# Three groups' loads issued by GpSimd, and the last pair addition ahead of VectorE's last division

## Chip, cores and metric
The kernel runs on one core of a Trainium2 chip. The metric is the device time of one execution in microseconds (us); the figure for the kernel before is the median of three runs.

## The reference, cut to what matters
An input of 8 batches x 1024 tokens x 512 features is layer-normed; from the normed rows an attention with 16 heads of 32 features is computed whose weights come from a hyperbolic distance between q and k, plus an FFN with int4-rounded weights and a low-rank part; both are added to the input.

```python
def _L0_attn_ref(x, Wq, Wk, Wv, Wo):
    q, k, v = (split_heads(x @ W.T) for W in (Wq, Wk, Wv))
    diff_sq = jnp.maximum(q_norm_sq + k_norm_sq - 2.0 * qk, 0.0)
    denom = jnp.maximum((1.0 - q_norm_sq) * (1.0 - k_norm_sq), 1e-06)
    cosh_arg = jnp.maximum(1.0 + 2.0 * diff_sq / denom, 1.0)
    attn = jax.nn.softmax(-jnp.arccosh(cosh_arg), axis=-1)
    return jnp.einsum('bhnm,bhmd->bhnd', attn, v) @ Wo.T   # heads joined
x = x + _L0_attn_ref(xn, Wq, Wk, Wv, Wo) + _L0_ffn_ref(xn, kernel, bias, a, b)
```

## The kernel before
Tokens are cut into 64 tiles of 128 rows (n for making q, k, v and the FFN, o for the output). The attention runs in 64 periods p. One period is one batch, one group of four heads and one half (512) of the queries; the keys of the batch come in eight blocks, called quads q, so there are 512 quads in all. A period has 16 steps k (s = 16 p + k); a step makes the distances of one pair of heads. The work on a quad passes through four engines: TensorE makes the distances in PSUM (L225, tile pU), ScalarE squares them (L529), VectorE subtracts and clamps (`clamp`, L866), ScalarE takes the root (`sinh`, L535), TensorE sums root times V (`sum_v`, L237, tile pO), VectorE adds two quads (`add_pair`, L871), and TensorE sums the pair over keys (`sum_one`, L253, tile pZ). In the last eight periods VectorE makes the squares of steps 7 and 15 itself (`square`, L849 and L851). Everything else is put between these steps by `behind(p, k)` on each engine; each engine works its own list in order and waits at semaphores.

The sums of a period go to HBM (`store_att`: att_d and z_d, L1092 and L1093). For a block of 512 tokens VectorE later inverts the sums of the weights (`invert_z`, L800), SyncE stores the inverses to rz_d (`store_rz`, L1147), and loads att_d and the broadcast inverses again as shares. A division then multiplies the two (L793), rounds to 16 bits (L794) and takes the rest (L795); TensorE multiplies both by Wo (L305, `output`).

The last eight output tiles are treated apart, in the order 56, 57, 60, 61, 62, 63, 58, 59. For tiles 60 to 63 (block 15), three of the four head groups are complete one pair of periods before the end. Their sums are loaded by `load_three` (L1163) into raw3 and rzb3, which lie in the tile xts, and GpSimd divides them in `divide_three` (L1026; the helper `ratio`, L1020 to L1024) into ah3 and al3, which lie in the tile Wv. The fourth group is divided straight from PSUM by `divide_last` (L819 to L825). TensorE does the nine products of the three groups of tile 60 at step 12 of the last period, those of tile 61 at steps 13 and 14, those of 62 and 63 behind the loop; the remaining three products of each tile come at the end. Tiles 56 and 57 are divided by VectorE (`divide(56)`), tiles 58 and 59 by GpSimd (`divide_two`, L1032; raw2 and rzb2 lie in Wq, the result in the tile Wkl).

SyncE issues all loads and stores of the loop from one list. In period 62 it loads the inputs of `invert_z` for three groups at step 9 (L1143, 24 KB), issues the 16 small copies of `pass_kv` (L1112, L1114) at step 12, and behind them, at step 13, the store of the inverses and `load_three`. VectorE inverts them at step 12 of period 62. In period 63, `spread_kv` at step 3 waits on VectorE for the small copies.

Of the kernel before, what the change touches and what calls it, by code (L numbers as in the profile page):

```python
# [10 lines left out]
B, N, DM, H = 8, 1024, 512, 16  # L11
HD = DM // H
P = 128
T = B * N
KC = DM // P
G4 = P // HD
NT = T // P
JC = N // P
HALF = 512
BLK = 512  # L20
TPB = BLK // P
NB = T // BLK
# [14 lines left out]
PERIODS = B * KC * 2  # L37
# [35 lines left out]
def fast(nc, io, scale, flags, v_d, res_d):  # L73
# [5 lines left out]
    with ExitStack() as ctx:  # L79
# [6 lines left out]
        def sem(name):  # L86
            return ctx.enter_context(nc.semaphore("s_" + name))
# [88 lines left out]
        divided, res_loaded, out_stored = sem("divided"), [sem("res_loaded0"), sem("res_loaded1")], [sem("out_stored0"), sem("out_stored1")]  # L176

        kv_spread, res_last_loaded = sem("kv_spread"), sem("res_last_loaded")
        raw2_loaded, raw3_loaded = sem("raw2_loaded"), sem("raw3_loaded")
        two_divided, three_divided, last_divided = sem("two_divided"), sem("three_divided"), sem("last_divided")  # L180
        flag_reduced, flag_shared = sem("flag_reduced"), sem("flag_shared")
        pool = Count(sem("pool"))
# [454 lines left out]
        def vector_program():  # L637
# [150 lines left out]
            def divide(n):  # L788

                v.wait_ge(raw_loaded, (n // 2 + 1) * 5 * 16)  # L790
                if n:
                    v.wait_ge(made["o"], n)
                v.wait_ge(dve.sem, dve.up(v.tensor_tensor(raw[:, :, :], raw[:, :, :], rzb[:, :, :], ALU.mult)))  # L793
                v.wait_ge(dve.sem, dve.up(v.tensor_copy(ah[:, :, :], raw[:, :, :])))  # L794
                v.tensor_tensor(al[:, :, :], raw[:, :, :], ah[:, :, :], ALU.subtract).then_inc(divided, 1)  # L795
# [66 lines left out]
            def clamp(q):  # L862
                cols = slice(0, 2 * HALF if 2 * q + 1 in by_vector else 4 * HALF)
                wait_squared(v, 2 * q)
                wait_squared(v, 2 * q + 1)
                v.tensor_scalar(root[:, q % RING, cols], root[:, q % RING, cols], CS * CS, CS * CS, ALU.max, ALU.subtract).then_inc(clamped, 1)  # L866
# [121 lines left out]
                    add_pair((s - 7) // 2)  # L988
            add_pair(QUADS - 3)
            clamp(QUADS - 1)  # L990
            divide(56)
            add_pair(QUADS - 1)
            divide_last()
            take_last(56, pU[:, 0:HALF])
            take_last(57, pU[:, HALF:2 * HALF])
# [9 lines left out]
        def gpsimd_program():  # L1005
            g = nc.gpsimd

            def add_bias(n):
                t = xt[n // 2 % 3][:, n % 2, :]
                g.wait_ge(xn_done, n + 1)  # L1010
                if n >= LEAD:
                    g.wait_ge(featT_made[0], n + 1)
                g.tensor_tensor(t, t, bias_b[:, :], ALU.add).then_inc(xb_done, 1)  # L1013

            def square_qk(n, s):
                g.wait_ge(taken["qk"[s]], n + 1)
                g.wait_ge(summed, 2 * n + s)
                g.tensor_tensor(sqr[:, :], qk[:, s, :], qk[:, s, :], ALU.mult).then_inc(squared_qk, 1)  # L1018

            def ratio(of, by, hi, lo):  # L1020

                g.wait_ge(pool.sem, pool.up(g.tensor_tensor(of, of, by, ALU.mult)))
                g.wait_ge(pool.sem, pool.up(g.tensor_copy(hi, of)))
                return g.tensor_tensor(lo, of, hi, ALU.subtract)  # L1024

            def divide_three():  # L1026

                g.wait_ge(raw3_loaded, 5 * 16)
                g.wait_ge(made["v"], NT)
                ratio(raw3, rzb3, ah3[:, 0:KC - 1, :], al3[:, 0:KC - 1, :]).then_inc(three_divided, 1)  # L1030

            def divide_two():  # L1032

                g.wait_ge(raw2_loaded, 5 * 16)
                g.wait_ge(made["k"], NT)
                ratio(raw2, rzb2, ah2, al2).then_inc(two_divided, 1)

            def everywhere(dst, col, after):
                g.wait_ge(after, 1)
                g.partition_all_reduce(dst, top[:, col:col + 1], P, bass.bass_isa.ReduceOp.max).then_inc(shared, 1)  # L1040

            everywhere(scale[:, 0:1], 0, summed_w["q"])
            everywhere(scale[:, 1:2], 1, summed_w["k"])
            everywhere(scale[:, 2:3], 2, largest["v"])
            everywhere(top[:, 6:7], 5, largest["f"])
            everywhere(scale[:, 4:5], 4, summed_w["f"])
            g.wait_ge(bias_loaded, 16)
            for n in range(LEAD):
                add_bias(n)
            for n in range(LEAD, NT):  # L1050
                square_qk(n, 0)
                square_qk(n, 1)
                if n == LEAD + 1:
                    everywhere(scale[:, 3:4], 3, largest["o"])
                add_bias(n)
            g.wait_ge(flag_reduced, 1)
            g.partition_all_reduce(flag_all[:, 1:2], flag_all[:, 0:1], P, bass.bass_isa.ReduceOp.max).then_inc(flag_shared, 1)
            divide_three()
            divide_two()

        def sync_program():
# [74 lines left out]
            def load_z(blk, step, periods, rows=H):  # L1138
                sy.wait_ge(att_stored, 32 * periods)
                if step:  # L1140
                    sy.wait_ge(divisors, step)
                    sy.wait_ge(rz_stored, 16 * step)
                sy.dma_start(zc[0:rows * P // H, 0, :], flat(z_d, blk, rows)).then_inc(z_loaded, 16)  # L1143

            def store_rz(blk, step, rows=H):
# [3 lines left out]
            def load_shares(n, step, of, by, loaded):  # L1149

                blk, cols = n // TPB, slice(n % TPB // 2 * 2 * P, (n % TPB // 2 + 1) * 2 * P)
                sy.wait_ge(rz_stored, 16 * (step + 1))
                sy.dma_start(of, att_d[blk * DM:(blk + 1) * DM, cols].rearrange("(g p) n -> p g n", p=P)).then_inc(loaded, 16)
                for h in range(G4):
                    src = rz_d[blk * H:(blk + 1) * H, cols].rearrange("(g h) n -> h g n", h=G4)[h:h + 1].to_broadcast([HD, KC, 2 * P])
                    sy.dma_start(by[h * HD:(h + 1) * HD, :, :], src).then_inc(loaded, 16)

            def load_raw(n, step):
                if n:
                    sy.wait_ge(divided, n // 2)  # L1160
                load_shares(n, step, raw[:, :, :], rzb[:, :, :], raw_loaded)

            def load_three():  # L1163

                blk, groups = NB - 1, KC - 1
                sy.wait_ge(rz_stored, 16 * (NB - 1))
                sy.wait_ge(taken["f"], NT)
                sy.dma_start(raw3, att_d[blk * DM:blk * DM + groups * P, :].rearrange("(g p) n -> p g n", p=P)).then_inc(raw3_loaded, 16)
                for h in range(G4):
                    src = rz_d[blk * H:blk * H + groups * G4, :].rearrange("(g h) n -> h g n", h=G4)[h:h + 1].to_broadcast([HD, groups, BLK])  # L1170
                    sy.dma_start(rzb3[h * HD:(h + 1) * HD, :, :], src).then_inc(raw3_loaded, 16)

            def load_res_last():
                sy.wait_ge(f_stored, NT * 16)
# [27 lines left out]
            def behind(p, k):  # L1202
# [25 lines left out]
                    load_res_last()  # L1228
                if p == PERIODS - 2 and k == 9:
                    load_z(NB - 1, NB - 2, p, H - G4)  # L1230
                if p == PERIODS - 2 and k == 13:
                    store_rz(NB - 1, NB - 2, H - G4)
                    load_three()
                if p == PERIODS - 1:
                    if k == 4:
                        load_res(56)
# [238 lines left out]
```

## Time and profile before

| | us |
|---|---|
| median of 3 runs | 2332.36 |
| lowest and highest run | 2332.36, 2335.15 |
| the profiled execution | 2332.11 |
| its span in the trace | 2330.3 |
| TensorE busy | 2197.1 (94%) |
| VectorE busy | 2087.2 (90%) |
| ScalarE busy | 2076.7 (89%) |
| GpSimd busy | 312.6 (13%) |

The time of the profiled execution is 1.8 us longer than its span. All positions below are us from the span's start. An engine's timeline gives start and length of each instruction; the length of one that has begun and cannot reach a resource includes that time. Idle time in front of an instruction stands in brackets with the instruction or transfer that ended it.

### The profile page before, as it was taken

How to read it: one execution, taken by the hardware profiler on the slowest of the kernel's cores; microseconds unless marked ns; L12 is line 12 of the kernel's file. 1: busy time of each engine (PE TensorE's matmuls, PEld its weight loads, DVE VectorE, ACT ScalarE, POOL GpSimd, SP SyncE). 2: the span in 40 equal slices, each digit the busy share in tenths (PEclk: the TensorE clock that was granted, in tenths of full speed). 3: DMA queues.
4: the chain of work that ended last, by engine and by line, in shares of the span. 5: the costliest groups of instructions: out<-in, count | busy, mean ns of one | idle time of the engine just before them, and what ended most of it. 6: DMA issues, size and time to landing. Idle time of an engine off the chain costs nothing.

```text
span 2330.3 us, 45533 instructions
## 1 busy us (share of the span) xinstructions
PE 2197.1 (94%) x17416; PEld 867.3 (37%) x17416; DVE 2087.2 (90%) x2794; ACT 2076.7 (89%) x1909; POOL 312.6 (13%) x193
## 2 busy tenths in 40 slices
PE   6999999999999999999999999999999999988886
PEld 2433333333343333333343333343343433322222
DVE  7778889899999999999999999999999999889897
ACT  4379999999999999999999999999999999999992
POOL 0101111111111111111111111111111111100003
PEclk9999999999999999999999999999999999999998
DMA  4343342534545343455425354354344544334433
GB/s 154 121 134 110 99 114 78 140 116 124 145 136 144 101 131 104 141 139 142 132 80 151 107 150 130 115 151 110 109 135 144 137 125 111 100 107 100 128 100 97
DMA packets 355428, 285.04 MB, mean 122 GB/s; under 512 B 81132, under 2 KB 294252, under 8 KB 355208
## 3 DMA queue, kind: packets, MB, share of 16 engines
q1 hardware_dynamic: 355208, 282.10, 42.8%
q8 instruction: 139, 2.28, 0.4%
q14 instruction: 81, 0.66, 0.1%
HBM read 159.77 MB, written 121.36 MB: 121 GB/s over the span
## 4 chain that ended last, share of the span: by engine, by line
PE 57%; ACT 18%; issue 11%; DVE 10%; DMA 1%; SPq 1%; POOL 1%; ACTq 0%; DVEq 0%; POOLq 0%
PE pM L305 20%; PE pO L237 12%; PE pU L225 12%; ACT root L529 9%; ACT root L535 7%; PE pZ L253 7%; DVE root L871 3%; DVE root L866 2%; PE pM L295 2%; ACT qk L556 1%; PE pM L278 1%; DVE kx L739 1%; PE pO L305 1%; PE pM L281 1%; PE pU L305 1%
## 5 line engine op out<-in xcount | busy, mean ns | idle before, releaser
L529 ACT ACTIVATE root<-pU 128x1024 f32<-128x1024 f32 x1008 | 1020.7, 1044 | 97.0 <-PE pU L225 90.2
L535 ACT ACTIVATE root<-root 128x2048 f32<-128x2048 f32 x512 | 992.2, 1938 | 45.3 <-DVE root L866 45.3
L866 DVE TENSOR_SCALAR root<-root 128x2048 f32<-128x2048 f32 (+1 forms) x512 | 647.1, 1264 | 73.2 <-ACT root L529 72.7
L225 PE MATMUL pU<-QS,KS 100*128 100x512 f16 x2048 | 611.5, 382 | 47.8 <-ACT root L529 43.8
L871 DVE TENSOR_TENSOR root<-root 128x2048 f32<-128x2048 f32 x256 | 586.3, 2290 | 1.9 <-PE pO L237 1.8
L237 PE MATMUL pO<-root,VX 128*32 128x512 f32 x4096 | 546.9, 606 | 2.0 <-ACT root L535 2.0
L1018 POOL TENSOR_TENSOR sqr<-qk 128x512 f32<-128x512 f32 x112 | 207.4, 1852 | 998.8 <-ACT qk L556 912.8
L225 PEld LDWEIGHTS pU<-QS,KS 100*128 100x128 f16 x2048 | 175.2, 98 | 390.6 <-ACT root L529 144.4
L253 PE MATMUL pZ<-root,ones 128*32 128x512 f32 x2048 | 273.4, 606 | 41.1 <-DVE root L871 41.0
L237 PEld LDWEIGHTS pO<-root,VX 128*32 128x32 f32 x4096 | 107.9, 110 | 257.9 <-issue 231.3
L1013 POOL TENSOR_TENSOR xts<-xts,bias_b 128x512 f32<-128x512 f32 x64 | 83.0, 1298 | 699.0 <-PE pM L295 642.3
L305 PE MATMUL pM<-Wqh,xT 128*128 128x512 f16 x480 | 162.3, 382 | 2.5 <-DVE f_o L785 1.5
L305 PE MATMUL pM<-Wkh,xT 128*128 128x512 f16 x480 | 161.6, 379 | 1.1 <-DVE Wkl L657 1.1
L305 PE MATMUL pM<-Wfh,xT 128*128 128x512 f16 x480 | 157.0, 379 | 0.0
L305 PE MATMUL pM<-Wvh,xT 128*128 128x512 f16 x480 | 152.5, 379 | 0.8 <-DVE Wvl L657 0.7
L253 PEld LDWEIGHTS pZ<-root,ones 128*32 128x32 f32 x2048 | 64.3, 111 | 207.0 <-issue 136.3
L721 DVE TENSOR_REDUCE nrm<-sqr 128x16 f32<-128x512 f32 x128 | 86.9, 679 | 35.3 <-POOL sqr L1018 29.8
L305 PE MATMUL pM<-Wvl,xT 128*128 128x512 f16 x240 | 90.9, 379 | 0.0
L305 PE MATMUL pM<-Wfl,xT 128*128 128x512 f16 x240 | 90.8, 378 | 0.0
L305 PE MATMUL pM<-Wkl,xT 128*128 128x512 f16 x240 | 90.7, 378 | 0.0
L305 PE MATMUL pM<-Wql,xT 128*128 128x512 f16 x240 | 90.2, 378 | 0.0
L556 ACT ACTIVATE qk<-pM,scale 128x512 f32<-128x512 f32 x120 | 83.8, 699 | 6.7 <-PE pM L305 6.7
(228 smaller groups left out, 2205.4 us busy)
## 6 DMA issues: line engine op xcount, KB each, us to landing
v_d<-v_o SPq DMA_DIRECT2D x64, 264.0 KB, 2.1
k_d<-kx SPq DMA_DIRECT2D x64, 264.0 KB, 2.1
KT<-k_d SPq DMA_DIRECT2D x64, 264.0 KB
VX<-v_d SPq DMA_DIRECT2D x64, 264.0 KB
xts<-in_x SPq DMA_DIRECT2D x32, 512.0 KB, 4.2
res_d<-f_o SPq DMA_DIRECT2D x64, 256.0 KB, 3.9
QS<-qh_d SPq DMA_DIRECT2D x128, 128.0 KB
KS<-kh_d SPq DMA_DIRECT2D x128, 128.0 KB
```

Of the source, the lines that this page charges most:

```text
L225: mm = pe.matmul(pU[:, col:col + HALF], KS[i][:, h, j * P:(j + 1) * P], QS[i][:, h, half * HALF:(half + 1) * HALF], start=True, stop=True)
L237: mm = pe.matmul(pO[h * HD:(h + 1) * HD, :], VX[p // 2 % 2][:, j, h, 0:HD], root[:, q % RING, h * HALF:(h + 1) * HALF], start=j == 0, stop ...
L253: mm = pe.matmul(pZ[h * HD:(h + 1) * HD, :], ones[:, :], root[:, (q - 1) % RING, h * HALF:(h + 1) * HALF], start=j == 1, stop=False)
L305: mm = pe.matmul(m[:, :], lo(c) if a else hi(c), w[b][:, c, :], start=r == 0, stop=r == 3 * KC - 1)
L529: act.activation(root[:, q % RING, cols], pU[:, cols], ACT.Square).then_inc(squared, 1)
L535: act.activation(root[:, q % RING, :], root[:, q % RING, :], ACT.Sqrt).then_inc(rooted, 1)
L556: act.activation(qk[:, s, :], banks[b][:, :], ACT.Copy, scale=scale[:, IQ + s:IQ + s + 1]).then_inc(taken["qk"[s]], 1)
L721: v.tensor_reduce(nrm[:, s, :], sqr[:, :].rearrange("p (h d) -> p h d", h=H), AX.X, ALU.add).then_inc(summed, 1)
L866: v.tensor_scalar(root[:, q % RING, cols], root[:, q % RING, cols], CS * CS, CS * CS, ALU.max, ALU.subtract).then_inc(clamped, 1)
L871: v.tensor_tensor(root[:, (q - 1) % RING, :], root[:, (q - 1) % RING, :], root[:, q % RING, :], ALU.add).then_inc(pair_added, 1)
L1013: g.tensor_tensor(t, t, bias_b[:, :], ALU.add).then_inc(xb_done, 1)
L1018: g.tensor_tensor(sqr[:, :], qk[:, s, :], qk[:, s, :], ALU.mult).then_inc(squared_qk, 1)
```

## The change
`load_three` moves from SyncE's list to GpSimd's. There it stands ahead of `divide_three`. It first waits until the FFN tiles and the sums of periods up to 61 are stored, issues the load of raw3, waits for the inverses (VectorE), stores them itself (rz3_stored), waits for that store, and issues the four broadcast loads. On SyncE the store of these inverses and `load_three` at step 13 of period 62 are gone, and the counts of rz_stored are adapted. On VectorE, `add_pair(QUADS - 1)` now stands ahead of `divide(56)`. On GpSimd, `divide_two` waits in addition for `divide(56)`.

```diff
             clamp(QUADS - 1)
+            add_pair(QUADS - 1)
             divide(56)
-            add_pair(QUADS - 1)
             divide_last()
...
+            def load_three():
+                blk, groups = NB - 1, KC - 1
+                rows = rz_d[blk * H:blk * H + groups * G4, :]
+                g.wait_ge(made["f"], NT)
+                g.wait_ge(taken["f"], NT)
+                g.wait_ge(att_stored, 32 * (PERIODS - 2))
+                g.dma_start(raw3, att_d[...].rearrange("(g p) n -> p g n", p=P)).then_inc(raw3_loaded, 16)
+                g.wait_ge(divisors, NB - 1)
+                g.dma_start(rows.rearrange("r (q n) -> (r q) n", q=P // H), zc[0:P - P // KC, 1, :]).then_inc(rz3_stored, 16)
+                g.wait_ge(rz3_stored, 16)
+                for h in range(G4):
+                    g.dma_start(rzb3[h * HD:(h + 1) * HD, :, :], src).then_inc(raw3_loaded, 16)
...
                 g.wait_ge(made["k"], NT)
+                g.wait_ge(divided, NT // 2 - 3)
                 ratio(raw2, rzb2, ah2, al2).then_inc(two_divided, 1)
...
+            load_three()
             divide_three()
             divide_two()
...
-                    sy.wait_ge(rz_stored, 16 * step)
+                    sy.wait_ge(rz_stored, 16 * min(step, NB - 2))
+                if step == NB - 1:
+                    sy.wait_ge(rz3_stored, 16)
...
-                if p == PERIODS - 2 and k == 13:
-                    store_rz(NB - 1, NB - 2, H - G4)
-                    load_three()
```

## Rows read from the trace of the kernel before

**Rows 1.** Who waited for whom, 2180 to 2331: total us, times, longest.
```profile
ACT root L529 <- PE pU L225: 9.1, 4, 7.4
PE pM L305 <- POOL Wvl L1024: 6.2, 1, 6.2
```

**Rows 2.** SyncE's timeline in periods 62 and 63: start, us, line, transfer, count.
```profile
2246.91 0.34 SPq L1143 DMA_DIRECT2D zc<-z_d  x1
...
2252.25 3.64 SPq L1112 DMA_DIRECT2D KV<-kvh  x4
...
2263.25 0.44 SPq L1147 DMA_DIRECT2D rz_d<-zc  x1
...
2265.24 1.97 SPq L1171 DMA_DIRECT2D xts<-rz_d  x4
```

**Rows 3.** GpSimd's timeline, both divisions: start, us, line, operation.
```profile
2273.54 5.11 POOL L1022 TENSOR_TENSOR xts<-xts 128x1536 f32<-128x1536 f32 x1 [179.26 <-DMA xts<-rz_d]
2278.72 2.34 POOL L1023 CAST Wvh<-xts 128x1536 f16<-128x1536 f32 x1
2281.14 3.94 POOL L1024 TENSOR_TENSOR Wvl<-xts,Wvh 128x1536 f16<-128x1536 f32 x1
2294.71 3.73 POOL L1022 TENSOR_TENSOR Wqh<-Wqh,Wql 128x1024 f32<-128x1024 f32 x1 [9.63 <-DMA Wql<-rz_d]
2298.51 1.38 POOL L1023 CAST Wkl<-Wqh 128x1024 f16<-128x1024 f32 x1
2299.97 2.99 POOL L1024 TENSOR_TENSOR Wkl<-Wqh,Wkl 128x1024 f16<-128x1024 f32 x1
```

**Rows 4.** VectorE's timeline, period 62 to step 14 of period 63.
```profile
2234.12 0.69 DVE L794 CAST ah<-shares 128x1024 f16<-128x1024 f32 x1
...
2250.08 0.54 DVE L800 RECIPROCAL zc<-zc 96x64 f32<-96x64 f32 x1
...
2264.23 0.23 DVE L806 COPY kv<-KV 100x128 f16<-100x128 f16 x1 [2.39 <-DMA KV<-kvl]
...
2273.04 2.28 DVE L871 TENSOR_TENSOR root<-root 128x2048 f32<-128x2048 f32 x1
2275.24 4.50 DVE L866 TENSOR_SCALAR root<-root 128x2048 f32<-128x2048 f32 x1
2279.66 0.74 DVE L841 SCALAR_TENSOR_TENSOR res_i<-pM,scale,res_i 128x512 f32<-128x512 f32 x1
...
2282.06 5.17 DVE L871 TENSOR_TENSOR root<-root 128x2048 f32<-128x2048 f32 x1
2287.15 1.22 DVE L866 TENSOR_SCALAR root<-root 128x2048 f32<-128x2048 f32 x1
```

**Rows 5.** VectorE's timeline from step 15 of period 63.
```profile
2291.54 1.23 DVE L849 TENSOR_SCALAR root<-pU 128x1024 f32<-128x1024 f32 x1 [3.17 <-PE pU L225]
...
2296.14 2.86 DVE L866 TENSOR_SCALAR root<-root 128x1024 f32<-128x1024 f32 x1
2298.92 2.05 DVE L793 TENSOR_TENSOR shares<-shares 128x1024 f32<-128x1024 f32 x1
2301.00 2.50 DVE L794 CAST ah<-shares 128x1024 f16<-128x1024 f32 x1
2303.54 1.23 DVE L795 TENSOR_TENSOR al<-shares,ah 128x1024 f16<-128x1024 f32 x1
2304.68 2.29 DVE L871 TENSOR_TENSOR root<-root 128x2048 f32<-128x2048 f32 x1
2309.43 3.36 DVE L819 RECIPROCAL z_s<-pZ 128x512 f32<-128x512 f32 x1 [2.46 <-PE pZ L260]
```

**Rows 6.** TensorE's timeline, matmuls.
```profile
2278.40 0.60 PE L225 MATMUL pU<-QS,KS 100*128 100x512 f16 x2
2285.23 0.58 PE L305 MATMUL pM<-Woh,Wvh 128*128 128x512 f16 x1 [6.22 <-POOL Wvl L1024]
...
2307.03 1.94 PE L253 MATMUL pZ<-root,ones 128*32 128x512 f32 x8 [2.70 <-DVE root L871]
...
2322.50 0.38 PE L305 MATMUL pU<-Woh,Wkl 128*128 128x512 f16 x1
```

**Rows 7.** ScalarE's timeline, the last root.
```profile
2299.03 1.91 ACT L535 ACTIVATE root<-root 128x2048 f32<-128x2048 f32 x1 [4.38 <-DVE root L866]
```

More of the change, by code:

```diff
@@ L178, in fast @@
         kv_spread, res_last_loaded = sem("kv_spread"), sem("res_last_loaded")
-        raw2_loaded, raw3_loaded = sem("raw2_loaded"), sem("raw3_loaded")
+        raw2_loaded, raw3_loaded, rz3_stored = sem("raw2_loaded"), sem("raw3_loaded"), sem("rz3_stored")
         two_divided, three_divided, last_divided = sem("two_divided"), sem("three_divided"), sem("last_divided")
@@ L1024, in ratio @@
                 return g.tensor_tensor(lo, of, hi, ALU.subtract)
+            def load_three():
[4 more added lines that the diff above has]
+                g.wait_ge(att_stored, 32 * (PERIODS - 2))
+                g.dma_start(raw3, att_d[blk * DM:blk * DM + groups * P, :].rearrange("(g p) n -> p g n", p=P)).then_inc(raw3_loaded, 16)
+                g.wait_ge(divisors, NB - 1)
+                g.dma_start(rows.rearrange("r (q n) -> (r q) n", q=P // H), zc[0:P - P // KC, 1, :]).then_inc(rz3_stored, 16)
+                g.wait_ge(rz3_stored, 16)
+                for h in range(G4):
+                    src = rows.rearrange("(g h) n -> h g n", h=G4)[h:h + 1].to_broadcast([HD, groups, BLK])
+                    g.dma_start(rzb3[h * HD:(h + 1) * HD, :, :], src).then_inc(raw3_loaded, 16)
             def divide_three():
@@ L1151, in load_shares @@
                 blk, cols = n // TPB, slice(n % TPB // 2 * 2 * P, (n % TPB // 2 + 1) * 2 * P)
-                sy.wait_ge(rz_stored, 16 * (step + 1))
+                sy.wait_ge(rz_stored, 16 * min(step + 1, NB - 1))
                 sy.dma_start(of, att_d[blk * DM:(blk + 1) * DM, cols].rearrange("(g p) n -> p g n", p=P)).then_inc(loaded, 16)
@@ L1161, in load_raw @@
                 load_shares(n, step, raw[:, :, :], rzb[:, :, :], raw_loaded)
[L1163 to L1171, printed above, removed]
             def load_res_last():
```

## The prediction
> **What bounds the kernel now.** I read the list of waits of the last 150 us first, then the timelines of the five engines from period 62 on, side by side. In the loop all three large engines are nearly full; what this change can touch are the last 90 us. The waits name one stall: TensorE stands 6.2 us for GpSimd's first division, and because the distances of steps 14 and 15 are queued on TensorE behind those products, ScalarE then stands 7.4 us [rows 1]. Going back, that division starts only at 2273.54, when its broadcast inverses land [rows 3]. Their inputs were ready long before: the sums of period 61 are in HBM at 2246.91, the inverses are made by 2250.62 (2250.08 + 0.54) [rows 2, 4]. What lies between is SyncE's list: 16 small copies occupy it from 2252.25 until the store of the inverses at 2263.25; the loads are issued until 2267.21 and the last lands 6.3 us later [rows 2, 3]. The second thing to see is at the end of VectorE's list: the last pair addition stands behind the division of tiles 56 and 57 and starts at 2304.68, although its last input, ScalarE's last root, is ready at 2299.03 + 1.91 = 2300.94 [rows 5, 7]. TensorE waits for it and begins pZ at 2307.03 [rows 6].
>
> **A cost that moves with the change: the port.** GpSimd and VectorE block each other whole instructions at a time. The clamp that starts at 2275.24 ends at 2279.74, 1.1 us after GpSimd's multiplication ends at 2278.65; the pair addition of 2282.06 ends at 2287.23, 2.15 us after GpSimd's subtraction ends at 2285.08 [rows 3, 4]. An operation that reads PSUM in between took its normal 0.74 [rows 4]. The other way round, GpSimd's first multiplication starts at 2273.54 while VectorE's addition runs until 2275.32 [rows 3, 4], so alone it needs 2278.65 - 2275.32 = 3.33 us for 1536 columns. In the same way its cast needs 2281.06 - 2279.74 = 1.3, its subtraction 2285.08 less about 2282.1 = 2.95: 7.6 us in all that VectorE's two-input and fast SBUF operations cannot use. The second division, worked out likewise, needs 2.2 + 0.9 + 2.0 = 5.1 (two thirds of 7.6). VectorE lost 3.3 + 0.3 + 2.9 = 6.5 us to the first one, then stood 3.17 us for TensorE before its square at 2291.54 [rows 4, 5].
>
> **Part 1, loads from GpSimd.** Removed: one store and five loads from SyncE's list, about 4 us of issue (2263.25 to 2267.21) [rows 2]; what follows them there are residual loads that nobody waits for, so this is worth nothing. Added on GpSimd: six DMA issues. GpSimd has nothing else to do then: it idled 179 us [rows 3], and nothing is queued behind its new waits but the two divisions. The load of raw3 can go at 2246.9 and is done before the inverses exist. The store goes at 2250.7. No DMA from GpSimd is in this trace, so its issue is bounded: from below by SyncE's 0.49 us for one broadcast load (1.97 / 4); from above by one round of VectorE's work on the port per issue (a clamp and a pair addition, 1.2 + 2.3 = 3.5 us). I take 1.2, nearer to SyncE's row, since VectorE holds the port only part of the time. Store issue and landing 1.2 + 1.5 (SyncE's store at 2263.25 was landed before 2264.8), four loads 4.8, landing 4 (below the 6.3 of before, as raw3 has already landed and half the bytes are left): 2250.7 + 2.7 + 4.8 + 4 = 2262.2. Ends: 2250.7 + 0.5 + 1.5 + 2 + 3 = 2257.7, and 2250.7 + 5 x 3.5 + 1.5 + 6.3 = 2276.
>
> From 2262.2 the division ends near 2273, against TensorE's need for it at 2279.0 (2278.40 + 0.60) [rows 6]: 6 us of cover, the stall goes. Two things are late next. TensorE itself: behind 2279.0 it has 9 products, one pair of distances, 5 products and the pair for step 15, 18 matmuls of about 0.216 us, so the square of step 15 can start at 2282.9 at the earliest. VectorE: had there been neither its 3.17 us of waiting nor the 6.5 us of blocking, it would be ready for this square at 2291.54 - 3.17 - 6.5 = 2281.9. But the blocking is not removed, it is moved to 2262 to 2273, where VectorE is as full as before. It can be absorbed there only by VectorE's wait of 2.39 us for the small copies, which ends at 2264.23 [rows 4], and by the 0.7 us copy from PSUM beside it. So 2281.9 + 7.6 - 2.4 - 0.7 = 2286.4, plus 0.6 because a start at 2262.2 catches only part of that idle time: 2287.0. The gain of this part is 2291.54 - 2287.0 = 4.5 us, not the 6.2 or 7.4 of the waits. If GpSimd starts after 2264.3, the idle time is missed: 2289.1, a gain of 2.4. If blocking cost nothing, 2282.9: a gain of 8.6.
>
> The page "SBUF — State Buffer" of the Trainium skill, section "SBUF: two separate sides", speaks against this part: a DMA issued from GpSimd has its descriptors written by GpSimd through the port it shares with VectorE, and waits while VectorE runs a fast-mode operation. No row here shows such a DMA; by that rule each issue waits for at most the end of a clamp. The same page's exclusive lock is what the clamp of 4.50 us shows [rows 4]. "DMA: Bandwidth & Descriptors", section "Latency and other measured facts", has about 1 us to the first byte on this path against 0.6; by it the start would stay within 1 us of mine.
>
> **Parts 2 and 3, the end.** They belong together. Let S be the start of VectorE's square of step 15, 2291.54 before; TensorE ended at 2322.88 = S + 31.3 [rows 5, 6]. After the change, from S: square and product 2.4, addition of the pair before 2.2, end at 4.6. The half clamp took 2.86 because GpSimd's second division held the port [rows 3, 5]; that division now waits, so the clamp takes 0.6 (half of a 1.22 clamp), end 5.2. Last root 1.9: 7.1. VectorE idles for it, 1.9 us that were filled before: the price of the new order. Last pair addition 2.25: 9.35. The division of 56 and 57 then runs free, about 3.2 (1.2 + 0.69 + 1.23 with gaps) instead of 5.8 from 2298.92 to 2304.77: 12.6. TensorE meanwhile: pO until 8.4, nine products of tile 63 until 10.35, pZ until 11.7, so pZ is ready before VectorE is. Then VectorE's reciprocal, 3.36, to 16.0, and its product to 16.6. Tiles 56 and 57 on TensorE: 24 x 0.216 = 5.2, to 17.8. GpSimd's second division starts at 12.65 and now meets VectorE's last division: multiplication to 14.9, cast to 15.9, subtraction to 17.9. VectorE's cast waits for that from 16.6 to 17.9, then 0.4 + 0.65: last_divided at 19.0. TensorE stands 1.2 us for it, does 12 products (2.6) to 21.6, and the 24 of tiles 58 and 59 to 26.8; their division was ready at 17.9, 3.7 us of cover. 31.3 - 26.8 = 4.5 us gained; I take 4.4. The largest terms are 2.3 + 2.6 us of blocking that go and 5.8 us of division that leave the path to pZ; against them 1.9 of waiting for the root and 1.3 + 1.2 of new waits. Bounds: 2 if the second division meets as much resistance as before (8.3 us from 2294.71 to 2302.96) and TensorE runs at its lower clock after its pauses, as it did in pZ, 1.94 us for eight matmuls [rows 6]; 5.7 if the cast slips in ahead.
>
> **Sum.** 4.5 + 4.4 = 8.9 us. The profiled execution, 2332.11 with a span of 2330.3, would be 2323.2 with 2321.4; it lies 0.25 below the median 2332.36, so for the median: 2323.5 us, 0.38% less. About 0.2% (4.7 us) is what a measurement of this kernel can tell from no change.
>
> **The rivals.**
> *Blocking is hidden* (chance 0.14): ScalarE has its own slack, and GpSimd may find the port free oftener. Then only TensorE's 2282.9 binds: 8.6 + 4.4 = 13, 2319.3. Against: VectorE's list around 2262 has one gap only [rows 4].
> *GpSimd's DMAs collide with the small copies* (0.14): 768 KB of broadcast on the same engines just while SyncE's 16 copies run (2252 to 2263) [rows 2]. TensorE and VectorE wait for the last of them (2.39 us already). At some 3 us of traffic it costs 2 to 3 us: 2326.
> *GpSimd's issues are slow, the loads come no earlier* (0.12): at 3 to 3.5 us each the start is 2273 to 2276, the first part gives 0, only the tail stays: 2328. This is also the case of a change that does not do what it says.
> *Slower than before* (0.06): the same mechanism further on. If VectorE's hold on the port keeps each of the five issues behind the inverses waiting more than one round, the start slips past 2273.5. It eats the tail's 4.4 us from 2278 on, that is from (2278 - 2250.7 - 1.5 - 6.3) / 5 = 3.9 us an issue; at 6 us each it is 2288.5, 15.0 - 4.4 = 10.6 us slower, 2343. For it: no row shows an issue on GpSimd; against it: VectorE's rounds are 3.5 us and it lets go after each instruction.
> *Forecast* (0.54): 2321 to 2325.5.
>
> **How the numbers follow.** The range is 2319 to 2328.5: from the hidden blocking to the slow issues; outside are the slower case and the rim of the others. Faster by over 0.2% (below 2327.7): forecast, hidden blocking, the collision and a little of the slow issues, 0.80. Within 0.2%: 0.13. Slower by over 0.2%: 0.07.
>
> **What would show it.** Right: GpSimd's first multiplication starts at 2258 to 2264; no wait of TensorE for the tile Wvl; a clamp and a pair addition 2 to 3 us too long between 2262 and 2275, with ScalarE waiting 3 to 4 us for a clamp there; the square of step 15 near 2287; the half clamp at 0.6 us, the pair addition ahead of the division; pZ starting at full clock; GpSimd's second division some 12.7 us behind the square, and VectorE's last cast too long by about 1.3. Wrong: a first division that starts after 2266 (the issue cost), a longer wait for the small copies (collision), a tail from S to TensorE's end above 29 us.

## The result, and the profile after

The changed kernel takes 2326.96 us (median of 9 runs, 2323.95 to 2328.41) against 2332.36 (9 runs, 2331.58 to 2336.15): a ratio of 0.9971, 95% interval 0.9961 to 0.9981. Forecast were 2323.5 with a range of 2319 to 2328.5, and 8.9 us less; measured are 5.4 us less: inside the range, and 3.5 us short of the gain. In a second session it was 2325.74 (6 runs) against 2333.37 (18 runs), 0.9964 [0.9951, 0.9976]. The profiled execution took 2324.13 with a span of 2322.4; it was the second fastest of the nine, so its 8.0 us below the profiled execution of before are more than the typical gain.

GpSimd's timeline of the changed kernel; beside it stands [rows 3]:

```profile
2247.77 1.06 POOL L1034 DMA_DIRECT2D xts<-att_d  x1 [152.41 <-DMA z_d<-z_s]
2250.97 0.58 POOL L1036 DMA_DIRECT2D rz_d<-zc  x1 [2.14 <-DVE zc L800]
2254.73 2.53 POOL L1040 DMA_DIRECT2D xts<-rz_d  x4 [3.17 <-DMA rz_d<-zc]
2264.79 3.64 POOL L1022 TENSOR_TENSOR xts<-xts 128x1536 f32<-128x1536 f32 x1 [7.52 <-issue]
2268.49 3.40 POOL L1023 CAST Wvh<-xts 128x1536 f16<-128x1536 f32 x1
2271.97 3.96 POOL L1024 TENSOR_TENSOR Wvl<-xts,Wvh 128x1536 f16<-128x1536 f32 x1
2300.23 2.35 POOL L1022 TENSOR_TENSOR Wqh<-Wqh,Wql 128x1024 f32<-128x1024 f32 x1 [24.30 <-DVE al L795]
```

The first division starts 8.7 us earlier, at 2264.79 where it was 2273.54 [rows 3]. Its multiplication did not start at once after the loads: their four issues are over at 2257.26, the landing takes 3.9 to 4.5 us from each issue, so the last is in near 2261, and the rest of the 7.52 us is charged to no other engine.

VectorE's timeline of the changed kernel; beside it stand [rows 4, 5]:

```profile
2263.77 0.23 DVE L806 COPY kv<-KV 100x128 f16<-100x128 f16 x1 [1.90 <-DMA KV<-kvl]
...
2265.65 4.92 DVE L871 TENSOR_TENSOR root<-root 128x2048 f32<-128x2048 f32 x1
2270.49 2.48 DVE L866 TENSOR_SCALAR root<-root 128x2048 f32<-128x2048 f32 x1
2272.90 1.21 DVE L849 TENSOR_SCALAR root<-pU 128x1024 f32<-128x1024 f32 x1
2274.14 2.88 DVE L851 SCALAR_TENSOR_TENSOR root<-root 128x1024 f32<-128x1024 f32 x1
...
2277.54 0.68 DVE L860 COPY z_s<-pZ 128x512 f32<-128x512 f32 x1
...
2282.51 0.55 DVE L800 RECIPROCAL zc<-zc 128x64 f32<-128x64 f32 x1 [0.29 <-DMA zc<-z_d]
...
2287.39 1.22 DVE L849 TENSOR_SCALAR root<-pU 128x1024 f32<-128x1024 f32 x1
...
2291.98 0.69 DVE L866 TENSOR_SCALAR root<-root 128x1024 f32<-128x1024 f32 x1
2294.65 2.29 DVE L871 TENSOR_TENSOR root<-root 128x2048 f32<-128x2048 f32 x1 [1.98 <-ACT root L535]
2296.86 1.22 DVE L793 TENSOR_TENSOR shares<-shares 128x1024 f32<-128x1024 f32 x1
...
2304.09 2.08 DVE L824 CAST Wvh<-o_s 128x512 f16<-128x512 f32 x1
```

The blocking has moved as forecast: an addition, a clamp and a product (4.92, 2.48, 2.88) lose 2.63 + 1.26 + 1.65 = 5.5 us at 2265 to 2277 against their normal 2.29, 1.22 and 1.23. The square of step 15 starts at 2287.39 (forecast 2287.0, before 2291.54 [rows 5]). Behind it the half clamp takes 0.69, VectorE idles 1.98 us for the last root, and the last cast takes 2.08 where it took 0.43 in the kernel before (2313.55).

The waits of the changed kernel from 2180 on (total, times, longest) and two lines of TensorE's timeline; beside them stand [rows 1, 6]:

```profile
ACT root L535 <- DVE root L866: 6.8, 5, 2.7
ACT root L529 <- PE pU L225: 3.3, 5, 0.9
DVE root L871 <- ACT root L535: 2.0, 1, 2.0
PE pM L305 <- DVE Wvl L825: 1.5, 1, 1.5
```

```profile
2306.95 0.39 PE L305 MATMUL pM<-Woh,Wvh 128*128 128x512 f16 x1 [1.48 <-DVE Wvl L825]
...
2314.52 0.38 PE L305 MATMUL pU<-Woh,Wkl 128*128 128x512 f16 x1
```

TensorE's 6.2 us for GpSimd are gone, and so are ScalarE's 7.4. In their place stand waits for clamps, for the last root and for VectorE's last division. TensorE ends at 2314.90. The stall had cost TensorE more than its 6.2 us: the nine products behind it ran at a granted clock of 0.50, 0.43 us apart instead of 0.22. In the kernel before they end where this pair begins:

```profile
2289.02 0.97 PE L225 MATMUL pU<-QS,KS 100*128 100x512 f16 x2
```

From 2285.23 [rows 6] that is 3.8 us, against 1.95 in the changed kernel (2282.77 to 2284.72, granted clock 1.00).

**A yardstick for all profiles.** Whole executions are displaced against each other before the change can act: VectorE's copy for `spread_kv` (L806), the last event that all the kernels share ahead of the square, starts between 2262.55 and 2269.94 in the fourteen profiles of this study. So each profile is read from that copy, A. S is the start of the square of step 15, E the end of TensorE's last matmul. Each row of S, E and A is one profile; A itself ends a wait of 1.8 to 2.4 us for the small copies, so some tenths in S - A say nothing. The medians carry the displacement as scatter of 1 to 2 us. "Before" of a row is the median of the kernel before in the same session.

| kernel | S - A | E - S | E - A | median, before | ratio [95%] |
|---|---|---|---|---|---|
| before | 27.3 | 31.3 | 58.6 | 2332.36 | |
| changed | 23.6 | 27.5 | 51.1 | 2326.96, 2332.36 | 0.9971 [0.9961, 0.9981] |
| after_again | 25.4 | 27.5 | 52.9 | 2325.74, 2333.37 | 0.9964 [0.9951, 0.9976] |
| config_early | 24.8 | 27.5 | 52.3 | 2325.76, 2333.37 | 0.9970 [0.9957, 0.9983] |
| tail_only | 27.4 | 27.5 | 54.9 | 2328.74, 2333.37 | 0.9982 [0.9972, 0.9991] |
| loads_only | 23.4 | 25.3 | 48.6 | 2323.50, 2333.37 | 0.9960 [0.9946, 0.9974] |
| wait_only | 27.5 | 25.3 | 52.8 | 2326.61, 2332.24 | 0.9978 [0.9969, 0.9988] |
| loads_wait | 23.4 | 25.3 | 48.7 | 2324.67, 2332.24 | 0.9966 [0.9954, 0.9978] |
| small_division | 19.2 | 27.5 | 46.7 | 2320.96, 2332.24 | 0.9949 [0.9934, 0.9964] |
| chunks | 22.3 | 25.3 | 47.5 | 2321.30, 2332.24 | 0.9955 [0.9939, 0.9970] |
| order_only | 27.6 | 29.0 | 56.6 | 2330.30, 2332.50 | 0.9992 [0.9981, 1.0003] |
| chunks_early | 21.3 | 25.3 | 46.5 | 2322.59, 2332.50 | 0.9961 [0.9947, 0.9976] |
| fine_early | 21.7 | 25.3 | 46.9 | 2326.67, 2332.50 | 0.9975 [0.9963, 0.9987] |
| invert_later | 23.2 | 27.5 | 50.7 | 2325.58, 2331.29 | 0.9975 [0.9965, 0.9986] |

### The profile page after: what moved, and what is told of

The parts are those of the page before. It is cut to its first block, busy times and chain, and to the rows that moved or that the text cites. A ratio compares the mean times of both kernels' runs of the same rounds, so it can differ in the third digit from the quotient of the medians.

```text
span 2322.4 us, 45534 instructions
## 1 busy us (share of the span) xinstructions
PE 2190.9 (94%) x17416; PEld 866.2 (37%) x17416; DVE 2083.1 (90%) x2794; ACT 2077.2 (89%) x1909; POOL 313.9 (14%) x199
## 4 chain that ended last, share of the span: by engine, by line
PE 57%; ACT 20%; issue 11%; DVE 10%; DMA 1%; SPq 1%; POOL 0%; ACTq 0%; DVEq 0%; POOLq 0%
PE pM L305 20%; PE pO L237 12%; PE pU L225 12%; ACT root L529 10%; ACT root L535 8%; PE pZ L253 6%; DVE root L871 3%; DVE root L866 2%; PE pM L295 2%; ACT qk L556 1%; PE pM L278 1%; DVE kx L739 1%; PE pO L305 1%; PE pM L281 1%; PE pZ L305 1%
```

## Experiments

### The changed kernel again

No edit.

> The changed kernel itself, once more, timed in the same rounds as the others. The profiled execution of it took 2324.1 us and its nine executions lie between 2324.0 and 2328.4, where the kernel before spreads far less around 2332.3. Theory 1 (the start of GpSimd's first division relative to VectorE's instructions changes from execution to execution): another profile shows a time up to 4 us longer, with the first multiplication of GpSimd starting more than 1 us away from 2264.8 or the blocked instructions of VectorE being others. Theory 2 (the spread comes from elsewhere): the stretch from 2262 to the square of step 15 is the same within 0.5 us and the difference lies in front of it or behind it.

It ran in 2325.74 us. Its profiled execution took 2327.47, 3.3 us more than the first. SyncE's and VectorE's timelines of it:

```profile
2280.56 0.51 SPq L1111 DMA_DIRECT2D z_d<-z_s  x1
2284.57 0.32 SPq L1163 DMA_DIRECT2D zc<-z_d  x1
```

```profile
2265.66 0.23 DVE L806 COPY kv<-KV 100x128 f16<-100x128 f16 x1 [1.97 <-DMA KV<-kvl]
...
2286.19 0.55 DVE L800 RECIPROCAL zc<-zc 128x64 f32<-128x64 f32 x1 [2.08 <-DMA zc<-z_d]
```

Neither theory holds whole. Its TensorE ends 3.7 us later than the first profile's; 1.9 us of that lie ahead of the copy (2265.66 against 2263.77), so theory 2 has that part. GpSimd's first multiplication starts 1.8 us later than in the first profile (2266.57), but so does the copy: 0.9 us lie between the two here, 1.0 there. The blocked instructions are the same ones, as long as before, so theory 1 falls. The other 1.8 us are a wait that the prediction did not have: VectorE stands 2.08 us for the input of its last `invert_z`, where it stood 0.29. The chain there is the copy of the sums (L860), their two stores to att_d and z_d, and the load of zc. That load waits for both stores and is issued 4.0 us after the second of them here, 2.0 in the first profile; which of the two landed last the trace does not tell. In the kernel before, nothing waited at this place: the inversion starts at 2280.32, back to back with the instruction in front of it. There 7.9 us lie between the start of the copy (2272.44) and the inversion, 3.3 of them the lengthening of the clamp of 4.50 us [rows 4]; here it was 6.8 with the wait, and 5.0 in the first profile.

### GpSimd's change of configuration brought forward

```diff
+            g.wait_ge(flag_shared, 1)
+            pool.up(g.tensor_tensor(flag_all[:, 0:1], flag_all[:, 0:1], flag_all[:, 0:1], ALU.mult))
             load_three()
```

> The changed kernel with one tiny multiplication (128x1) on GpSimd right behind the maximum over partitions of the flag, ahead of the loads. Theory 1: GpSimd's start at 2264.8 is set by the change of its configuration back from the partition maximum, an instruction which now stands behind the four load issues that end at 2257.3 (6.8 us of idle time of the same kind stand in the profile of before between the maximum at 51.1 and the multiplication at 58.3). Then the first division starts when the loads have landed, at 2260.7 to 2261.5, and blocked instructions of VectorE start earlier; from the port account the square of step 15 moves by only 0.5 to 1.0 us (2286.4 to 2286.9), the time by as much, since the 7.6 us of blocking stay. Theory 2: the loads from GpSimd land only at 2264.7; then nothing moves.

GpSimd's timeline, the tiny multiplication first:

```profile
2103.61 0.18 POOL L1076 TENSOR_TENSOR flag_all<-flag_all 128x1 f32<-128x1 f32 x1 [7.18 <-issue]
...
2256.64 2.83 POOL L1040 DMA_DIRECT2D xts<-rz_d  x4 [2.89 <-DMA rz_d<-zc]
2263.66 3.75 POOL L1022 TENSOR_TENSOR xts<-xts 128x1536 f32<-128x1536 f32 x1 [4.20 <-DMA xts<-rz_d]
```

The cause of the late start is shown: the 7 us now stand in front of the tiny multiplication, and the idle time behind the issues is 4.20 us instead of 7.52 and is ended by the landing. The profile has no record of the change of configuration itself, only this idle time in front of the first elementwise instruction behind a partition maximum. (The 6.8 us that the expectation quotes are from the profile of the changed kernel; the kernel before has 7.38 at the same place, ahead of the multiplication at 58.06.) Taken from the copy A, the division starts 2.2 us ahead of it (2263.66 against 2265.90) where it started 1.0 us behind (2264.79 against 2263.77). But nothing is gained: S - A is 24.8 against 23.6, the median 2325.76 against 2325.74. The 5.04 us of GpSimd's subtraction and a clamp of 4.13 now fall together, and ScalarE waits 3.51 us at one time. VectorE's own loss is no larger than in the changed kernel (1.36 + 0.65 + 2.91 = 4.9 us), but it then stands 1.54 us for TensorE in front of the square. Without the waits for the inversion, 0.27 and 0.29 us, S - A is 24.5 against 23.3, so in these profiles the forecast 0.5 to 1.0 us were wrong in sign. Theory 1 holds for the start and fails for what it is worth: here an earlier start with holds of 1.3 to 3.3 us brought nothing.

### Parts 2 and 3 without part 1

The kernel before with both edits of the tail.

> The kernel before with parts 2 and 3 alone: the last pair addition ahead of the division of tiles 56 and 57, GpSimd's second division behind it; the loads stay with SyncE. Forecast by the steps of the prediction: the square of step 15 stays at 2291.5, TensorE's end moves from 31.3 to 27.5 us behind it (27.5 is what the changed kernel shows), 3.8 us gained: 2328.5. Rival: without the earlier loads the second division would in any case have been out of the way, and the order gives under 1 us: 2331.5.

2328.74 us, the forecast 2328.5: E - S goes from 31.3 to 27.5, S - A stays. The two parts together are worth 3.8 us on the kernel before, not the 4.4 of the prediction. The forecast took its 3.8 from the changed kernel's own profile; what the run adds is that they do not need part 1.

### Part 1 without parts 2 and 3

```diff
-            add_pair(QUADS - 1)
             divide(56)
+            add_pair(QUADS - 1)
...
-                g.wait_ge(divided, NT // 2 - 3)
```

> The changed kernel without parts 2 and 3: loads from GpSimd, but the old order on VectorE and no wait of the second division for the first of VectorE. Theory 1 (the parts add up): the square of step 15 at 2287.4, TensorE's end 31.3 behind it as before, time about 2328.2, 4 us above the profiled changed kernel. Theory 2 (the parts overlap): with the square 4 us earlier the inputs of the second division, whose loads SyncE issues from 2287.1 on and which take 6 us, land only at 2296, 8.6 us behind the square where it was 3.2; so it blocks neither the half clamp nor the division of 56 and 57, VectorE fills its wait for the last root with that division, and TensorE ends about 25.2 us behind the square: 2.3 us faster than the changed kernel, about 2321.8 for a profile as fast as 2324.1.

VectorE's and GpSimd's timelines:

```profile
2286.62 1.22 DVE L849 TENSOR_SCALAR root<-pU 128x1024 f32<-128x1024 f32 x1
...
2291.21 0.69 DVE L866 TENSOR_SCALAR root<-root 128x1024 f32<-128x1024 f32 x1
2291.82 1.22 DVE L793 TENSOR_TENSOR shares<-shares 128x1024 f32<-128x1024 f32 x1
...
2294.94 2.29 DVE L871 TENSOR_TENSOR root<-root 128x2048 f32<-128x2048 f32 x1
2298.61 3.36 DVE L819 RECIPROCAL z_s<-pZ 128x512 f32<-128x512 f32 x1 [1.38 <-PE pZ L260]
```

```profile
2296.91 2.54 POOL L1022 TENSOR_TENSOR Wqh<-Wqh,Wql 128x1024 f32<-128x1024 f32 x1 [21.49 <-DMA Wql<-rz_d]
```

Theory 2 holds: 25.3 us from S to E (forecast 25.2), 2323.50 us, 2.2 less than the changed kernel in the same session. The two medians rest on 5 and 6 runs whose intervals overlap; it is E - S, the same within 0.03 us in every profile of either tail, that tells them apart. Once the square comes 4 us earlier, the inputs of the second division land 10.3 us behind it (2296.91 - 2286.62; the forecast had 8.6), where it was 3.2. It can no longer block the half clamp. VectorE's division of tiles 56 and 57 fits whole into the wait for the last root, and the addition follows without a gap.

### Part 3 alone, part 2 alone, and parts 1 and 3

Part 3 alone and part 2 alone are made from the kernel before; the third is the changed kernel without the new order on VectorE.

```diff
                 g.wait_ge(made["k"], NT)
+                g.wait_ge(divided, NT // 2 - 3)
```

> The kernel before with part 3 alone: GpSimd's second division waits for VectorE's division of tiles 56 and 57; the order on VectorE and the loads stay. Theory 1 (the order of the pair addition gains, as the prediction had it): this alone gives the 2.3 us of the half clamp and little more, TensorE's end 29 us or more behind the square of step 15, at best 2330. Theory 2 (only the wait gains, the new order costs what VectorE idles for the last root): the half clamp takes 0.69, the division of 56 and 57 fills the wait for the root, pair addition at 8.3 us behind the square, TensorE's end about 25.3 behind it as in the kernel with the loads alone, 31.3 - 25.3 = 6 us gained: 2326.3 to 2327, about 2 us faster than parts 2 and 3 together (2328.7).

> The kernel before with part 2 alone: the last pair addition ahead of the division of tiles 56 and 57; GpSimd's second division does not wait. Theory 2 (the new order by itself costs, the wait gains): the half clamp is blocked as before and ends 7.5 us behind the square of step 15, the last root is ready at 9.4, the pair addition meets GpSimd's subtraction and ends at about 12.6, VectorE's division at 15.8, TensorE's end 28.5 to 29 us behind the square where it was 31.3, and where the wait alone gave 25.3: about 2329.7 against 2326.6. If the order were what gains, it would be at 27.5 or less behind the square: 2328 or less.

> The changed kernel without part 2: loads from GpSimd and the wait of the second division, but the division of 56 and 57 ahead of the last pair addition, as before. Theory 2: the same as with the loads alone, since the wait is over (the division ends near 2295) before the inputs land (2296.9): TensorE's end 25.3 us behind the square of step 15, median within 0.7 us of 2323.5, and 2.2 us faster than the changed kernel. Theory 1: the pair addition late again, 1 us or more slower than the changed kernel.

Part 3 alone gives 6.1 us from S to E (31.3 to 25.3) and 2326.61 us. Its profile comes from an execution that is displaced by 5.7 us ahead of the copy, so the median counts here, not its time. Part 2 alone gives 2.3 us (29.0) and 2330.30 us, within its interval of no change. Its VectorE timeline shows where the rest stays:

```profile
2290.12 1.22 DVE L849 TENSOR_SCALAR root<-pU 128x1024 f32<-128x1024 f32 x1 [3.44 <-PE pU L225]
...
2294.72 2.85 DVE L866 TENSOR_SCALAR root<-root 128x1024 f32<-128x1024 f32 x1
2299.55 3.28 DVE L871 TENSOR_TENSOR root<-root 128x2048 f32<-128x2048 f32 x1 [1.98 <-ACT root L535]
```

Both together give 3.8. So the wait is the part that gains, and on top of it the new order costs 2.25 us. The medians point the same way but do not part; the traces do. Where the 2.25 us go shows in loads_wait, which differs from the changed kernel in the order alone:

```profile
2299.08 3.36 DVE L819 RECIPROCAL z_s<-pZ 128x512 f32<-128x512 f32 x1 [1.38 <-PE pZ L260]
...
2303.20 0.43 DVE L824 CAST Wvh<-o_s 128x512 f16<-128x512 f32 x1
```

```profile
2296.10 3.81 POOL L1022 TENSOR_TENSOR Wqh<-Wqh,Wql 128x1024 f32<-128x1024 f32 x1 [20.23 <-DMA Wql<-rz_d]
```

The new order adds the 1.98 us of waiting for the root, but takes away a wait of 1.38 for pZ: the reciprocal starts 12.6 us behind S (2299.98 in the changed kernel) instead of 12.0, which is 0.6 us. The other 1.65 us are the last cast, 2.08 instead of 0.43: with VectorE's division of tiles 56 and 57 late in the list, GpSimd's second division, which waits for it, starts 12.8 us behind S instead of 9.0 and still holds VectorE up at the cast. In loads_wait it ends at 2303.23, as the cast begins. 0.6 + 1.65 = 2.25. With the loads early, the wait of part 3 has nothing left to do: loads_wait and loads_only have the same 25.3, and their medians, 2324.67 and 2323.50, do not part within the scatter (the first is 1.2 us above its forecast, which allowed 0.7).

### The first division on 16 of 512 columns

```diff
-                ratio(raw3, rzb3, ah3[:, 0:KC - 1, :], al3[:, 0:KC - 1, :]).then_inc(three_divided, 1)
+                ratio(raw3[:, :, 0:16], rzb3[:, :, 0:16], ah3[:, 0:KC - 1, 0:16], al3[:, 0:KC - 1, 0:16]).then_inc(three_divided, 1)
```

> The changed kernel in which GpSimd's first division works only on the first 16 of 512 columns of each of the three groups; the rest of the operands of the tiles 60 to 63 is left undivided (it keeps what lay there), everything else is as it was. It takes away the blocking between GpSimd and VectorE there and nothing else. Theory 1 (the first part's gain is held down by the blocking): the square of step 15 starts at TensorE's bound 2282.9 to 2283.5 instead of 2287.4, no clamp or addition is longer than normal, the time is 4 us below the changed kernel: about 2322. Rival (the blocked time would be idle anyway, something else sets the square): within 1 us of the changed kernel.

```profile
2265.28 0.23 DVE L806 COPY kv<-KV 100x128 f16<-100x128 f16 x1 [1.93 <-DMA KV<-kvl]
...
2278.93 0.55 DVE L800 RECIPROCAL zc<-zc 128x64 f32<-128x64 f32 x1 [0.77 <-DMA zc<-z_d]
...
2284.44 1.22 DVE L849 TENSOR_SCALAR root<-pU 128x1024 f32<-128x1024 f32 x1 [0.55 <-PE pU L225]
```

Theory 1 holds: S - A falls by 4.5 us to 19.2. Counted from the copy of the kernel before, the square would start at 2264.23 + 19.16 = 2283.39, inside the forecast 2282.9 to 2283.5, and it is TensorE that VectorE now waits for, 0.55 us. What keeps the first part at 3.7 us instead of 8.2 is the blocking between GpSimd and VectorE. The median is 2320.96, 11.3 below the kernel before.

### The first division in smaller pieces

From loads_wait; the second and third have the configuration brought forward too, the third in halves of 256 columns.

```diff
-                ratio(raw3, rzb3, ah3[:, 0:KC - 1, :], al3[:, 0:KC - 1, :]).then_inc(three_divided, 1)
+                for c in range(KC - 1):
+                    last = ratio(raw3[:, c, :], rzb3[:, c, :], ah3[:, c, :], al3[:, c, :])
+                last.then_inc(three_divided, 1)
```

> The kernel loads_wait with GpSimd's first division cut into its three groups: nine instructions of 512 columns instead of three of 1536. The blocked time in all is the same 7.6 us (plus some 0.3 us of overhead), but VectorE gets its turn after at most 1.1 us instead of 3.3. Theory 1 (only the sum counts, VectorE's list is full): the square of step 15 moves by less than 1 us. Theory 3 (the length of one hold counts, since ScalarE's slack absorbs short holds): ScalarE's waits for clamps, 3.6 us in the changed kernel, go down to under 1.5 us and the square comes 1.5 to 2.5 us earlier.

> The kernel chunks (nine instructions of 512 columns for the first division) with the tiny multiplication that brings GpSimd's change of configuration forward. All positions are taken from VectorE's copy for spread_kv in the same trace, since whole executions are shifted against each other. Theory 3 (short holds are absorbed, and an earlier start gives more room): the start moves from 0.4 us behind that copy to about 2 us ahead of it, TensorE's wait of 1.5 us for the first division goes, the square of step 15 comes at 21.0 to 21.8 us behind the copy instead of 22.25, the median 0.5 to 1 us under that of chunks (2321.3). Rival (as with the unchunked one, an earlier start only meets VectorE at a worse phase): the square at 22.3 or later, the median the same or above.

> As chunks_early, the first division in 18 instructions of 256 columns. A hold is at most 0.6 us; the sum of the holds grows by what each instruction costs beyond its columns. Theory 3: the gain of short holds goes on, but the more instructions eat it: the square of step 15 within 0.5 us of chunks_early. Theory 1 (only the sum of the holds counts): later than chunks_early by the added cost of nine instructions, 9 x 0.1 to 0.2 = 1 to 2 us.

VectorE's timeline of chunks:

```profile
2264.68 2.76 DVE L871 TENSOR_TENSOR root<-root 128x2048 f32<-128x2048 f32 x1
2267.36 1.63 DVE L866 TENSOR_SCALAR root<-root 128x2048 f32<-128x2048 f32 x1
2268.91 1.21 DVE L849 TENSOR_SCALAR root<-pU 128x1024 f32<-128x1024 f32 x1
2270.15 2.19 DVE L851 SCALAR_TENSOR_TENSOR root<-root 128x1024 f32<-128x1024 f32 x1
2272.26 1.09 DVE L866 TENSOR_SCALAR root<-root 128x1024 f32<-128x1024 f32 x1
...
2273.88 2.64 DVE L871 TENSOR_TENSOR root<-root 128x2048 f32<-128x2048 f32 x1
2276.44 2.30 DVE L866 TENSOR_SCALAR root<-root 128x2048 f32<-128x2048 f32 x1
...
2280.17 0.55 DVE L800 RECIPROCAL zc<-zc 128x64 f32<-128x64 f32 x1 [0.77 <-DMA zc<-z_d]
```

VectorE loses 0.47 + 0.41 + 0.96 + 0.40 + 0.35 + 1.08 = 3.7 us, not 5.5. More of the holds lies beside VectorE's reads of PSUM (L849 here with its normal 1.21); that this is the whole of the difference is not shown. Ahead of the square ScalarE waits for clamps 1.2 us instead of 3.6. S - A is 22.3, 1.1 less than in loads_wait; theory 1, by which it should move by less than 1, fails narrowly, and theory 3's 1.5 to 2.5 are not reached either. The 1.9 us less of blocking are partly eaten by the wait for the inversion's input, 0.77 us, which loads_wait does not have: 1.9 - 0.8 = 1.1. TensorE also waits 1.50 us for the division, which now ends later, but VectorE does not stand for TensorE in front of the square. With the earlier start both waits are gone and S - A is 21.3, inside the forecast 21.0 to 21.8. VectorE's loss is then still 3.6 us, so most of the 1.0 us gained is the 0.77 of the inversion and not TensorE's wait, as the expectation had it. The halves lose VectorE 3.1 us, but their profile has the 0.77 again, and S - A is 21.7: within the 0.5 us of theory 3, and not the 1 to 2 us later of theory 1. From the copy to the end chunks_early is the shortest complete kernel, 46.5 us against 58.6 before. By medians, chunks has 2321.30 (4 runs) and chunks_early 2322.59 (6 runs): the scatter does not separate them, and the 0.5 to 1 us by which chunks_early was to be faster are not seen. Both lie further below the kernel before of their session (10.9 and 9.9 us) than the changed kernel (5.4 and 7.6), though their intervals overlap those of the changed kernel. fine_early's median of 2326.67 (12 runs, 2319.79 to 2328.01) is not explained by its profile, which is that of its fastest execution; what the slower ones wait for stays open.

### VectorE's last inversion one step later

```diff
-                    if k == 11:
+                    if k == 12:
                         invert_z(NB - 1)
```

> The changed kernel with VectorE's last inversion of sums (invert_z of step 11 of period 63) one step later, behind the clamp of step 12. In the changed kernel this inversion waited 0.3 us in one profile and 2.1 us in the other for its input, whose store takes 2.0 or 4.0 us to land; nothing in the kernel before waited there. Theory: the moved place hides 1.16 us (one clamp) of that wait: none left where the store lands in 2 us, 0.9 us left where it takes 4; the square of step 15 at 23.3 us behind the copy for spread_kv in the first case, 24.3 in the second (23.6 and 25.4 before); the median 0.5 to 1 us below that of the changed kernel, which its scatter of about 1.5 us may hide. Rival: the wait is not on the path, and the square stays at 23.6 or later.

```profile
2284.98 1.21 DVE L866 TENSOR_SCALAR root<-root 128x2048 f32<-128x2048 f32 x1
2286.12 0.54 DVE L800 RECIPROCAL zc<-zc 128x64 f32<-128x64 f32 x1
2286.58 2.22 DVE L871 TENSOR_TENSOR root<-root 128x2048 f32<-128x2048 f32 x1
```

The wait is gone and S - A is 23.2 (forecast 23.3, 23.6 in the first profile). The load of zc followed the stores of the sums by 1.8 us in this profile, so the case of 4 us was not seen. The median 2325.58 is 5.7 us below the kernel before of its session; against the changed kernel's 5.4 and 7.6 that says nothing.

## Why the prediction was right, and where it missed

*TensorE's stall goes:* right. The division ends at 2275.93, TensorE reads it at 2282.77.

*The blocking moves with the loads and holds part 1 down:* right, shown by small_division. 4.5 us were forecast for part 1, with 8.6 if blocking cost nothing; the profiles show 27.3 - 23.6 = 3.7, and 8.2 without the blocking. The rival "blocking is hidden" falls. That the square came at 2287.39, so near the 2287.0, was luck in part. A start at 2264.79 misses VectorE's idle time, and for that case the prediction had 2289.1 and a gain of 2.4. It came out better because VectorE lost 5.5 us and not the 7.6 of GpSimd's three instructions: the square L849 read PSUM beside the subtraction at its normal 1.21 us, and the sum counted only the copy of 0.7 (L856) as such cover. 2281.9 + 5.5 = 2287.4; the 0.3 us of wait for the inversion's input and the copy's start 0.5 us earlier in this profile nearly cancel. So the cost that moves was right as a mechanism, and too large in size by 2.1 us. (Of the 6.5 us lost before, the 0.3 is 0.2: that clamp took 1.36 where 1.16 is normal behind an inversion.)

*Start of the first division, 2262.2:* missed by 2.6 us. The sum had issue and landing, and in these two misses cancelled: 2.53 us for four issues where 4.8 were taken, the store landed 3.5 us after its issue where 1.5 was taken; the landing of the loads was 3.9 where 4 was. They were in near 2261. Left out was the change of GpSimd from the partition maximum back to elementwise work. It was needed in the kernel before too, but was over inside 179 us of idle time [rows 3]; now it stands behind the issues of the loads. config_early shows it. The section "Instruction dispatch" of the page "GPSIMD Engine Reference" of the Trainium skill gives about 6 us for loading code at the first call of a freshly loaded kernel, with no instruction of its own in the profile. Here 7.0 to 7.5 us lie between the last issue and the first multiplication in seven profiles; that they are this loading is not shown. The late start did not decide the time, though: bringing it forward gained nothing.

*A term that was missing:* VectorE's last inversion now waits for its input, 0.3 and 2.1 us in the two profiles of the changed kernel; in the other profiles with early loads and the inversion in its old place it is nothing (three times), 0.3 or 0.8 us. The prediction followed the division's inputs but not this second chain through HBM, whose cover had been a blocked clamp. This is what separates 3.7 from 1.9 us for part 1. Together with the tail that makes 7.5 and 5.7 us from the copy to the end; the medians of two sessions say 5.4 and 7.6, the forecast was 8.9.

*The tail, 4.4 us:* 3.8 by tail_only. The step from S to VectorE's last division was right within 0.5 us (forecast 19.0 behind S, TensorE resumes at 19.56). What failed is "they belong together". Part 3 gives 6.1 us on the kernel before, part 2 takes 2.25 of them back; and part 1 by itself brings the 6.1, since it shifts the second division behind the clamp. The changed kernel's 27.5 behind S are therefore 2.25 us worse than what part 1 alone has. The prediction named both prices, 1.9 us of waiting for the root and 1.3 us of VectorE's last cast blocked by the second division (measured 1.65), and booked them against gains that the old order would have had as well. The lower clock that its bounds allowed for did not come: pZ's eight matmuls, 1.94 us before [rows 6], take 1.06; the granted clock of the stretch is 0.50 there and 1.00 here, 1.2 and 2.4 GHz.

*The small copies collide with GpSimd's loads:* falls. The wait for them is 1.90 us, it was 2.39 [rows 4]. *Slow issues on GpSimd, and slower than before:* fall. An issue takes 0.55 us, and the first of the four, issued during a clamp that ran from 2254.32, 0.92. The page "SBUF — State Buffer" of the Trainium skill, section "SBUF: two separate sides", has the descriptors held up while VectorE runs a fast-mode operation. In this profile 0.4 us of one issue are the most that the issues leave for it; whether the store's 3.5 us to landing, against SyncE's 1.5, hold more of it is not shown.

## What to carry to other kernels

When a transfer is moved earlier, the work that it feeds moves with it, and its contention too: count what that work blocks at the new place, and take the work away in one run to see the bound. Edits to a tail should be priced one by one on top of the edit ahead of them; here two that gained 3.8 us on the old kernel cost 2.25 on the new one. Long instructions on GpSimd beside a full VectorE were worth cutting into pieces here, 1.9 us less lost by VectorE; the whole then ends later, so look at who waits for it. And when an instruction gets shorter, look at what its length had covered: the last inversion's input was such a case.

## What was not expected of the hardware

- The first elementwise instruction behind a partition maximum starts about 7 us late on GpSimd (7.0 to 7.5 in the profiles with the loads in front of it, 7.18 in front of the tiny multiplication of config_early; 4.2 with the change done earlier, which is then the landing).
- A DMA issued by GpSimd occupies it for 0.55 us (a broadcast load of 192 KB, three of the four; the first took 0.92) to 1.06 us (768 KB). The 24 KB store was reported landed 3.5 us after its issue, where SyncE's took 1.5.
- The load that waits for the two stores of the sums by SyncE (256 KB and 8 KB) followed the issue of the second by 1.7 to 4.0 us.
- The sum of what VectorE loses is not fixed by the sum of GpSimd's holds: three instructions cost it 5.5 us, nine with the same work 3.7, eighteen 3.1.
